# Transformer decoder layer on one core: the product with the values goes ahead of the other batches' tiles in TensorE's and ScalarE's order

### What does this kernel compute?

```python
k_new = concat([keys @ Wk.T + bk, key_grid @ Wgk.T + bgk], axis=1)      # 333 keys, split in 16 heads
v_new = concat([values @ Wv.T + bv, key_grid @ Wgv.T + bgv], axis=1)
q = queries @ Wq.T + bq
att = einsum('bhqd,bhdk->bhqk', q, k_new) * scale
att = concat([where(attention_mask, -inf, att[..., :nk]), att[..., nk:]], axis=-1)
out = einsum('bhqk,bhkd->bhqd', softmax(att), v_new)
x = layernorm(x + out @ Wo.T + bo)
```

### What does the change do?

In every interval the product with the values of pair j - 1 is issued behind the next queries' projection and ahead of the others, where it stood behind them; ScalarE's read of that product moves in the same way, ahead of its reads of the others. VectorE's and GpSimd's orders are as before, and so are all tiles, sizes and semaphores.

```diff
@@ TensorE, period(p), for each j: scores, queries, then
                         queries(p + 1, 0)
-                    others(p, j)
                     if attend:
                         pe.wait_ge(masked_ready, STEPS * p + 4 * j + 1)
                     if j == 0 and route:
...
                         weighted_values(p - 1, PAIRS - 1)
                     if j > 0 and attend:
                         weighted_values(p, j - 1)
+                    others(p, j)
                     if attend:
                         transposes(p, j, 0)
                         transposes(p, j, 1)
```

### Where does the old version spend its time?

How to read it: one execution, slowest core, us unless ns; L and a number is a source line. 1 busy time by engine, 2 the same in 40 slices (tenths; PEclk the granted TensorE clock), 3 DMA queues, 4 the chain that set the end, 5 groups by cost and what they waited for, 6 DMA issues and landing times. The chain is left out here.

```text
span 2920.4 us, 66037 instructions
## 1 busy us (share of the span) xinstructions
PE 2639.5 (90%) x18368; PEld 2034.7 (70%) x18368; DVE 1658.7 (57%) x6379; ACT 1787.8 (61%) x4892; POOL 1658.8 (57%) x1641
## 2 busy tenths in 40 slices
PE   3999999999999999999999999999999999959930
PEld 2777777777777777777777777777777777649920
DVE  2455555655555565656555655555565656545546
ACT  2666666666666666666666666666666666636623
POOL 1556666666666666666666666666666666510057
PEclk8999999999999999999999999999999999969965
DMA  6011001110101110011001100101110010023246
GB/s 218 24 31 34 25 26 33 33 33 29 32 25 32 33 32 30 29 31 32 23 24 31 31 31 27 30 24 31 31 31 30 26 30 18 12 112 130 94 140 220
DMA packets 67917, 137.91 MB, mean 47 GB/s; under 512 B 9031, under 2 KB 17618, under 8 KB 65440
## 3 DMA queue, kind: packets, MB, share of 16 engines
q1 hardware_dynamic: 61728, 125.00, 13.2%
q0 software_dynamic: 6144, 12.37, 1.4%
HBM read 108.20 MB, written 33.55 MB: 49 GB/s over the span
## 5 line engine op out<-in xcount | busy, mean ns | idle before, releaser
L998 POOL TENSOR_SCALAR prob<-prob,inv_total 128x333 f32<-128x333 f32 x512 | 593.3, 1159 | 727.6 <-DVE inv_total L751 727.2
L745 DVE CUSTOM_DVE_ANT_0 masked<-score,mask_add 128x333 f32<-128x333 f32 x1024 | 475.9, 502 | 512.8 <-PE score L425 497.9
L628 ACT ACTIVATE prob<-masked,low 128x333 f32<-128x333 f32 x1024 | 576.4, 565 | 252.7 <-DVE low L745 252.7
L635 ACT ACTIVATE prob_t<-prt 128x384 f32<-128x384 f32 x1024 | 474.5, 490 | 96.9 <-PE prt L453 78.2
L453 PE MATMUL prt<-consts,prob 128*128 128x128 f32 x3072 | 475.9, 278 | 1.6 <-POOL prob L998 1.6
L453 PEld LDWEIGHTS prt<-consts,prob 128*128 128x128 f32 x3072 | 345.3, 145 | 101.4 <-issue 77.2
L467 PE MATMUL score<-prob_t,v_s 128*64 128x256 f32 (+1 forms) x3072 | 388.8, 388 | 0.7 <-ACT prob_t L635 0.7
L425 PE MATMUL score<-k_s,q_s 64*128 64x333 f32 x2048 | 356.1, 466 | 0.0
L761 DVE TENSOR_TENSOR o_t_lo<-score,o_t_hi 128x256 fp32r<-128x256 f32 x256 | 107.7, 421 | 379.2 <-ACT o_t_hi L641 379.2
L467 PEld LDWEIGHTS score<-prob_t,v_s 128*64 128x64 f32 (+1 forms) x3072 | 198.2, 136 | 156.1 <-issue 73.0
L963 POOL TENSOR_SCALAR mask_add<-mask_in 128x1024 bf16<-128x1024 uint8 x256 | 272.5, 1064 | 21.6
(11 more groups left out here) (173 smaller groups left out, 6131.4 us busy)
## 6 DMA issues: line engine op xcount, KB each, us to landing
mask_in<-in_mask SPq DMA_DIRECT2D x128, 256.0 KB, 2.8
f_t_in<-in_f_t SPq DMA_DIRECT2D x32, 333.0 KB, 2.9
x_t_in<-in_x_t SPq DMA_DIRECT2D x32, 256.0 KB, 2.9
x_in<-in_x SPq DMA_DIRECT2D x32, 256.0 KB, 3.0
x_dram<-x SPq DMA_DIRECT2D x32, 256.0 KB, 2.1
wi_in<-in_wi SPq DMA_DIRECT2D x8, 1024.0 KB, 6.1
wo_in<-in_wo_e SPq DMA_DIRECT2D x8, 1024.0 KB, 8.4
base<-x_dram SPq DMA_DIRECT2D x32, 256.0 KB, 3.5
```

The costliest lines, as they stand in the source:

```text
L628: act.activation(prob[:, m, 0:NK], masked[:, m, :], ACT.Exp, bias=low[:, c:c + 1], scale=-1.0, accum_out=total[:, c:c + 1]).then_inc(prob_ ...
L635: act.activation(prob_t[:, i, :, t * P:t * P + P], prt[m % 2][:, 0:PW].rearrange("p (k q) -> p k q", k=3), ACT.Copy).then_inc(prob_t_ready, 1)
L745: dve.tensor_tensor_reduce(masked[:, m, :], score[m][:, 0:NK], mask_add[:, c % (4 * RING), :], -SCALE, 3e38, ALU.add, ALU.min, low[:, c:c ...
L998: pool.tensor_scalar(prob[:, m, 0:NK], prob[:, m, 0:NK], inv_total[:, c:c + 1], None, ALU.mult).then_inc(pool_weighted, 1)
```

### How long did it take before?

| | |
|---|---|
| median of three runs | 2920.88 us (2919.8 to 2923.02) |
| the profiled execution: time, span | 2922.24 us, 2920.4 us |
| TensorE busy | 2639.5 us, 90% of the span |
| ScalarE busy | 1787.8 us, 61% |
| VectorE, GpSimd busy | 1658.7 us and 1658.8 us, 57% each |
| mean granted clock of TensorE | 0.969 of full speed |

### Did it help?

Faster: a run takes 3.3% less time than it did.

The changed kernel takes 2824.94 us (median), the kernel before 2921.89 us in the same comparison: a ratio of 0.9669, 95% interval 0.9652 to 0.9686.

The account below looks back on a forecast made before the run. TensorE, busy 90% of the span, was taken to set the pace. Waits of 52.9 + 14.4 = 67.3 us, less 3 us for ScalarE's copies, gave 2920.9 - 64 = 2857 us, between 2838 and 2888.

Parts of the forecast that it names:

- TensorE's gaps, filled: Before the others' first tile in j = 3, 6 and 7: the 1.52 us product with the values fills TensorE's waits.
- the sum of the waits: TensorE's waits on the path: 52.9 us for the masks and 14.4 us for the split input, 67.3 us.
- The deduction for ScalarE's copies, 3 us: Transposes right behind the others: ScalarE's copies could take some gain back, so 3 us were taken off.
- 0.18 us of room: In j = 7, third transpose at 1007.77 against ScalarE's copies done at 1007.59: still behind them, but closely.
- The way to a slower kernel that it named: ScalarE's copies 1 us late in three intervals, 31 periods: 93 us back against 67 gained, 2947 us; slower had chance 0.05.
- ScalarE's earlier rounding: ScalarE rounds the product sooner, so VectorE's remainder no longer stands behind the others' reads; no size given.

### Why the forecast had the right cause and too small a size

The forecast took 64 us off the kernel's time, and 97 us came off (2921.89 to 2824.94 us). The main cause is that TensorE stood still for 2.86 us in every period before, counted from start to start of its matmuls, and that the product with the values now fills that time.

**The cause: TensorE's gaps, filled. This held.** A period does one batch in eight intervals j = 0 to 7, one per pair of heads. TensorE works in program order, and in four of the eight it stood still between the queries' projection and the first of the other batches' tiles, because VectorE had not yet read the score whose bank the tile takes (j = 3, 4, 7), or because GpSimd's split of the next input came later still (j = 6). The product with the values, 1.5 us, needs neither, and now runs in that time. With TensorE's order changed alone the kernel took 2825.83 us, so this half of the change is the whole of its gain. With the order of before and only the tile of the fourth bank put last in j = 3 and j = 7 it took 2853.37 us, 67 us less, so there it is the wait for the fourth mask that is saved. For j = 4 and j = 6 (0.35 and 0.69 us per period) the traces alone speak, no run isolates them; the two are what is missing when the change is made in j = 3 and j = 7 only (2855.04 us). In j = 6 the change did two things at once: the product fills the gap, and GpSimd's split ends 1.19 us into the interval, where it ended at 2.65 before. How the 0.69 us divide between them is not shown.

A tile that waits held up work that was ready behind it: before, the product in j = 3 began at 1044.11, behind all the others, although the gap ended only at 1041.59 and by then its bank was long free (first mask read out at 1040.04) and its last operand copied (1039.11). The Trainium skill, in "TensorE: Matmul & The Clock Gate", § "Step-by-step: what each phase is for", states that matmuls stay in program order and that only weight loads are pulled ahead of them. The trace agrees, by the times just named.

**The size: this failed.** The step that failed is the sum of the waits. The forecast took 67.3 us from the list of matmul waits (27.2 and 25.7 us for the masks, 14.4 us for the split input) as all the time that lay on the path; it was 89 us, and the gap of j = 4 stood in the sum with nothing. That list counts a gap from the modelled end of the matmul before it. The kernel before in j = 3:

```profile
1040.40 0.28 PE L360 MATMUL proj<-x_t_lo,wq_hi 128*128 128x256 f32 x1
...
1040.53 0.28 PE L360 MATMUL proj<-x_t_hi,wq_lo 128*128 128x256 f32 x1
...
1041.59 0.19 PEld L360 LDWEIGHTS score<-wv_hi,f_t_hi 128*128 128x128 f32 x1 [1.00 <-DVE low L745]
```

The matmuls of this projection follow each other every 0.12 us, though each is drawn 0.28 us long. The next one came 1.06 us after the last: 0.94 us were lost, where the matmul's bracket said 0.79 and that of the weight load for the same tile says 1.00. In j = 4 the matmul has no bracket at all:

```profile
1050.86 0.28 PE L360 MATMUL proj<-x_t_hi,wq_lo 128*128 128x256 f32 x1
...
1051.14 0.08 DVE L745 DVE_READ_ACCUMULATOR2_ANT low<- 128x1 f32 x1
...
1051.28 0.19 PEld L360 LDWEIGHTS score<-wv_hi,f_t_hi 128*128 128x128 f32 x1 [0.35 <-DVE low L745]
1051.28 0.50 PE L360 MATMUL score<-wv_hi,f_t_hi 128*128 128x512 f32 x1
```

Yet 1051.28 - 1050.86 - 0.12 = 0.30 us are lost, and the third mask's read, done at 1051.22, ends them. In j = 6, where the last matmul of the queries started at 1069.97, 0.64 us were lost and the bracket says 0.48:

```profile
1069.31 1.28 POOL L977 TENSOR_TENSOR f_t_lo<-f_t_in,f_t_hi 128x512 fp32r<-128x512 f32 x1
...
1070.23 0.08 DVE L745 DVE_READ_ACCUMULATOR2_ANT low<- 128x1 f32 x1
...
1070.72 0.19 PEld L360 LDWEIGHTS score<-wv_hi,f_t_hi 128*128 128x128 f32 x1 [0.68 <-DVE low L745]
1070.73 0.50 PE L360 MATMUL score<-wv_hi,f_t_hi 128*128 128x512 f32 x1 [0.48 <-POOL f_t_lo L977]
```

Counted from start to start, the queries' part of an interval took 1.76, 1.12, 1.46 and 1.76 us in j = 3, 4, 6 and 7 against 0.81 in the others: 0.95 + 0.31 + 0.65 + 0.95 = 2.86 us per period, 89 us in 31 periods, where the forecast had 67. The measured gain of the 31 periods is 90.4 us; the other 6.6 of the 97.0 us between the profiled spans are 4.2 in the last batch, 3.4 in the start-up, whose work was not moved, and -1.0 in the experts. The list of the weight loads' waits in the kernel before would have said it:

```profile
PEld score L360 <- DVE low L745: 64.5, 95, 1.0
...
PEld score L552 <- DVE low L745: 32.5, 31, 2.3
```

Its 97.0 us are close to the 90.4 of the periods and 4.2 of the last batch, and its 95 waits are three per period (j = 3, 4 and 6) and two more, where the matmuls' list had 38. It has the length and not always the cause: in j = 6 it names the mask, read out by 1070.31, where the split ended last, at 1070.59.

Busy time hid a part of the gain as well: the same 18368 matmuls were 2639.5 us busy before and 2612.6 after, so of the 97.0 us only 70.1 came out of the idle time (2920.4 - 2639.5 = 280.9 us before, 210.8 after). The weight loads' busy time stayed within 0.4% (2034.7 and 2041.3 us). The Trainium skill, in "Perfetto Trace Analysis", § "Identifying the Most-Contended Engine", states that matmul busy time is not a good measure of how close a kernel is to roofline, because pipelined instructions look smaller in the trace, and names the matmuls' share of the peak rate and the weight loads' busy share instead. The trace agrees that matmul busy time misleads; here it is by matmuls drawn longer than their distance, 0.28 us for 0.12.

**The deduction for ScalarE's copies, 3 us, was not needed.** The forecast saw 0.18 us of room for the copies of the transposes in j = 7; the trace after has 0.22, and one wait of 0.3 us in the whole span. The way to a slower kernel that it named, copies that come late for the third transpose, is real, but for another change: with ScalarE's order alone moved the kernel took 2995.25 us, and TensorE's transposes waited 31 times for the copies, 15.5 us in all by the list of matmul waits.

**ScalarE's earlier rounding was credited as a help; it is worth nothing that can be measured here.** With TensorE's order alone moved the ratio to the kernel before was 0.9672 (0.9656 to 0.9688), with both 0.9669 (0.9652 to 0.9686).

**Not foreseen, and small:** the product costs 0.09 us more to start behind the queries (0.905 us for their part, against 0.813), part of it given back (j = 0 kept its length), and j = 1, 2 and 5 are 0.03 to 0.10 us longer: 0.17 us per period in the four intervals without a gap.

### What carries over to other kernels?

Give an engine that works in order first what is ready and then what must wait: here one independent piece of 1.5 us, put in front of the tiles that wait, filled four gaps of 0.3 to 0.95 us per period. Price a gap of TensorE from start to start of the matmuls around it, less their usual distance, and compare it with the weight loads' list of waits; the matmuls' own brackets left out about 0.16 us per gap here, and one gap in four altogether. Where two engines share an order, ask what happens when only one is moved: here ScalarE, which reads the product, could keep the old order at no cost (2825.83 us), but moved ahead alone it cost 74 us.

### What did the runs show of the hardware beside this?

Some small VectorE operations of the router became up to seven times as long, with the same code, because they now run while GpSimd prepares masks (L963) and adds to the values (L971). In j = 7 VectorE's remainder of the product starts 4.9 us into the interval, where it started at 8.8 before, and the router's ranks (L867) follow it at 5.2 instead of 9.2; the first addition stays at 6.5. The timeline of j = 7 after, VectorE and GpSimd:

```profile
1041.89 1.05 POOL L963 TENSOR_SCALAR mask_add<-mask_in 128x1024 bf16<-128x1024 uint8 x1
...
1042.14 0.81 DVE L871 TENSOR_TENSOR seen<-seen,onehot 128x8 f32<-128x8 f32 x1
1042.99 0.16 DVE L872 SCALAR_TENSOR_TENSOR kept_rank<-rank 128x2 f32<-128x2 f32 x1
1043.03 1.26 POOL L971 TENSOR_TENSOR v_s<-v_s,v_bias 128x512 f32<-128x512 f32 x1
1043.18 1.14 DVE L874 TENSOR_SCALAR beyond<-rank 128x2 f32<-128x2 f32 x1
```

L871 and L874 took 0.17 us each before, when GpSimd was through; here each ends within 0.03 us of the end of the GpSimd operation that was running, at 1042.94 and 1044.29. Over the span L871, L874 and L879 rose from 15.8 to 90.8 us of busy time, and VectorE's in all from 1658.7 to 1726.0. With TensorE's order alone moved the ranks started at 8.8 us, L874 and L879 kept their length, L871 took 0.33 us, and the kernel took 2825.83 us against 2824.94, so the longer operations cost the end nothing that shows. The Trainium skill's "GPSIMD Engine Reference", § "1. Specifications", states that GpSimd shares its access to SBUF with VectorE's operations that have two SBUF inputs or run in a two-port mode. The rows agree for L871, which reads two tensors. L872, which reads one tensor as both of its inputs, took 0.16 us here, but it began 0.04 us ahead of GpSimd's addition; with ScalarE's order alone moved it began behind one and took 1.13 us in the mean. L874 reads one and was held, and no row here shows in which mode it ran.
